# Casting the q, k, v weights from float32 a second time and storing them one cycle later

## The diff under test

The stores of the 12 tiles at the start are gone. For indices 8 to 11 (subtile 2) `load_wq` does nothing; instead GpSimd casts the tile from the float32 input into `wq_buf` once TensorE has used the slot, and SyncE stores it from there behind the same token. `load_wq` starts with index 12. The casts of the first gate and up tiles, and ScalarE's copies of held results into the third pair's place, no longer wait for stores of q, k, v tiles.

```diff
@@ wq_landed
+        elif idx < 3 * NPR:
+            eng.wait_ge(c_wq[9 + t], 16 * (idx - 2 * NPR + 2))
         else:
-            eng.wait_ge(s_wq[t], 16 * (idx - 2 * NPR + 1))
+            eng.wait_ge(s_wq[t], 16 * (idx - 3 * NPR + 1))
@@ wq_stored
-        eng.wait_ge(st_wq[i], 16)
+        eng.wait_ge(st_wqt[i % 3], 16 * (i // 3 + 1))
@@ SyncE
         def store_wq(i):
-            wq_landed(s, i // 3, i % 3)
-            s.dma_start(out=wq_s[i], in_=wq_home(i // 3, i % 3)).then_inc(
-                st_wq[i], 16)
+            wq_landed(s, 2 * NPR + i // 3, i % 3)
+            s.dma_start(out=wq_s[i],
+                        in_=wq_home(2 * NPR + i // 3, i % 3)).then_inc(
+                            st_wqt[i % 3], 16)
...
         def load_wq(idx, t):
             i = 3 * (idx % NPR) + t
+            if idx < 3 * NPR:
+                return
             wq_stored(s, i)
-            if idx == 2 * NPR:
+            if idx == 3 * NPR:
                 wq_stored(s, 9 + t)
...
-        for i in range(12):
-            store_wq(i)
         for n in range(NR0):
             store_ring(n)
...
                 if idx + 1 < NPR * NSG:
                     load_wq(idx + 1, "kqv".index(kind))
+                if 2 * NPR <= idx + 1 < 3 * NPR:
+                    store_wq(3 * (idx + 1 - 2 * NPR) + "kqv".index(kind))
@@ GpSimd, cast_gu
                 g.wait_ge(p_held, held_no("kqv"[M], a) + 1)
-                wq_stored(g, 3 * a + M)
@@ GpSimd, the cycles
+            if kind in ("k", "v", "q"):
+                idx = sg * NPR + a + 1
+                if 2 * NPR <= idx < 3 * NPR:
+                    t = "kqv".index(kind)
+                    g.wait_ge((p_k, p_q, p_v)[t], live(idx))
+                    if idx > 2 * NPR:
+                        wq_stored(g, 3 * (idx - 1 - 2 * NPR) + t)
+                    g.dma_start(out=wq_buf[:, t * 2048:(t + 1) * 2048],
+                                in_=wq_in[3 * (idx - 2 * NPR) + t]).then_inc(
+                                    c_wq[9 + t], 16)
@@ ScalarE, copies of held results
-                if n >= 6:
-                    wq_stored(s, 6 + "kqv".index(kind[1]))
```

More of the change, by code:

```diff
@@ L419, in build_nc @@
     s_fin = sem("s_fin")
-    st_wq = [sem(f"st_wq{i}") for i in range(12)]
+    st_wq = [sem(f"st_wq{i}") for i in range(6)]
+    st_wqt = [sem(f"st_wqt{i}") for i in range(3)]
     st_wg = [sem(f"st_wg{i}") for i in range(3)]
@@ L507, in gu_kept @@
         if early(M):
-            eng.wait_ge(st_wq[early_no(kind, M)], 32)
+            eng.wait_ge(st_wq[early_no(kind, M)], 16)
             return
@@ L806, in _ @@
         for kind, sg, a, b in steps("", PE_C0, PE_CY, PE_END):
-            if kind == "w":
+            if kind in ("k", "v", "q"):
[8 more added lines that the diff above has]
+                                    c_wq[9 + t], 16)
+            elif kind == "w":
                 for j in range(6 if sg == 0 and a == 0 else 0, NJ):
```

## The computation

```python
qkv = x @ w_qkv                       # x: 16 x 2048 x 1024
q, k, v = split(qkv);  q = elu(q) + 1;  k = elu(k) + 1
# per head, for two decays d: run(t) = d * run(t-1) + (k*v or k)(t)
out_f = q * run_kv_f / sum(q * run_k_f);  out_s = the same with the other decay
x = layernorm(x + concat(out_f, out_s) @ w_out)
h = silu(x @ w_gate.T / 127) * (x @ w_up.T / 127)     # hidden 3072, int32 weights
x = layernorm(x + h @ w_down.T / 127)
```

## Where the time went without the edit

| what | value |
|---|---|
| median of 3 runs | 1675.7 us (1675.25 to 1678.53) |
| profiled execution, its own time | 1672.64 us |
| its span (slowest core) | 1671.1 us |
| TensorE busy | 1600.4 us (96%) |
| VectorE busy | 914.1 us (55%) |
| ScalarE busy | 698.3 us (42%) |
| hardware queue (SyncE's transfers) | 242.34 MB, 49.1% of 16 engines |
| software queue (GpSimd's casts) | 54.54 MB, 18.1% of 16 engines |

### Profiler output for the unedited kernel

One profiled execution on the slowest core, in us unless ns is written; L12 is line 12 of the kernel. 1 busy time (PEld: TensorE's weight loads), 2 busy tenths in 40 slices (PEclk: granted clock), 3 DMA queues, 4 the chain that ended last, 5 costly groups with the idle time before them and its releaser, 6 DMA issues.

```text
span 1671.1 us, 23241 instructions; the slowest of 8 cores (1660.5 to 1671.1 us)
## 1 busy us (share of the span) xinstructions
PE 1600.4 (96%) x7394; PEld 721.5 (43%) x7394; DVE 914.1 (55%) x1166; ACT 698.3 (42%) x812; POOL 81.0 (5%) x148
## 2 busy tenths in 40 slices
PE   5788899999999999999999999999999999999998
PEld 2333344344444444444444444444444444444443
DVE  4986763457644566446735476355764556622212
ACT  3444653235623555136551265424562355511312
POOL 3011000201000000001000010000100000000000
PEclk9998999999999999999999999999999999999999
DMA  9999969997558575566665674665755645453831
GB/s 176 200 209 190 217 169 259 218 244 224 166 162 211 154 228 171 157 177 179 187 177 152 176 214 142 188 159 164 217 170 163 174 146 181 125 155 85 290 114 51
DMA packets 161448, 298.35 MB, mean 179 GB/s; under 512 B 67123, under 2 KB 67124, under 8 KB 161332
## 3 DMA queue, kind: packets, MB, share of 16 engines
q1 hardware_dynamic: 140596, 242.34, 49.1%
q0 software_dynamic: 20736, 54.54, 18.1%
HBM read 276.89 MB, written 46.14 MB: 193 GB/s over the span
## 4 chain that ended last, share of the span: by engine, by line
PE 83%; DMA 6%; ACT 6%; SPq 3%; issue 2%; POOL 0%; DVE 0%; ACTq 0%; DVEq 0%; POOLq 0%
PE C_ps L860 17%; PE D_ps L860 16%; PE A_ps L842 11%; PE C_ps L986 8%; PE D_ps L986 8%; PE B_ps L842 5%; PE C_ps L963 5%; PE D_ps L963 5%; DMA ring<-wq 3%; DMA ring<-wo 2%; ACT junk L1104 1%; ACT L1141 1%; SPq L571 1%; PE B_ps L923 1%; DMA ring<-wo_s 1%
## 5 line engine op out<-in xcount | busy, mean ns | idle before, releaser
L860 PE MATMUL C_ps<-y1T,wg_buf 128*128 128x512 bf16 x1488 | 351.9, 379 | 10.3 <-ACT sgb L1141 10.3
L860 PE MATMUL D_ps<-y1T,wu_buf 128*128 128x512 bf16 x1488 | 352.8, 380 | 0.0
L1281 DVE TENSOR_TENSOR hbuf<-D_ps,sgb 128x512 bf16<-128x512 f32 x192 | 130.8, 684 | 203.1 <-PE D_ps L860 109.5
L1141 ACT ACTIVATE sgb<-C_ps,cv_sb 128x512 bf16<-128x512 f32 x192 | 129.2, 687 | 248.4 <-PE C_ps L860 247.5
L860 PEld LDWEIGHTS C_ps<-y1T,wg_buf 128*128 128x128 bf16 x1488 | 144.5, 98 | 189.4 <-issue 17.3
L860 PEld LDWEIGHTS D_ps<-y1T,wu_buf 128*128 128x128 bf16 x1488 | 146.0, 98 | 176.8 <-issue 2.2
L1104 ACT ACTIVATE junk<-work,stat 128x1024 bf16<-128x1024 f32 x60 | 68.8, 1147 | 345.7 <-DVE stat L1262 218.0
L986 PE MATMUL C_ps<-ring,hbuf 128*128 128x512 bf16 x624 | 185.6, 379 | 0.0
L986 PE MATMUL D_ps<-ring,hbuf 128*128 128x512 bf16 x624 | 185.6, 379 | 0.0
L842 PE MATMUL A_ps<-xT,wq_buf 128*128 128x512 bf16 x800 | 182.1, 381 | 0.3 <-ACT ring L1059 0.3
L963 PE MATMUL C_ps<-ring,concat 128*128 128x512 bf16 x480 | 145.9, 386 | 13.0 <-DMA ring<-wo 9.8
(11 more groups left out here) (180 smaller groups left out, 1391.6 us busy)
## 6 DMA issues: line engine op xcount, KB each, us to landing
wg_buf<-wg_s SPq DMA_DIRECT2D x84, 512.0 KB, 4.2
wu_buf<-wu_s SPq DMA_DIRECT2D x84, 512.0 KB, 4.9
ring<-wd_s SPq DMA_DIRECT2D x150, 256.0 KB, 2.9
wq_buf<-wq_s SPq DMA_DIRECT2D x72, 512.0 KB, 3.5
ring<-wo_s SPq DMA_DIRECT2D x112, 256.0 KB, 3.1
out<-work POOLq DMA_DIRECT2D x28, 512.0 KB, 7.9
xy<-x POOLq DMA_DIRECT2D x32, 256.0 KB, 17.2
ring<-wd POOLq DMA_DIRECT2D x32, 256.0 KB, 11.7
```

The costliest lines, as they stand in the source:

```text
L860: m = t.matmul(ps[:, U % 2 * 512:U % 2 * 512 + 512], wbuf[:, woff + ki * 128:woff + (ki + 1) * 128], y1T[:, ki * ST:(ki + 1) * ST], start= ...
L1141: s.activation(sgb[U % 4][:], C_ps[:, U % 2 * 512:U % 2 * 512 + 512], AF.Silu, scale=cvap("inv127")).then_inc(a_sil, 1)
L1281: v.tensor_tensor(hbuf[:, a * ST:(a + 1) * ST], D_ps[:, U % 2 * 512:U % 2 * 512 + 512], sgb[U % 4][:], OP.mult).then_inc(v_h, 1)
```

## On the chip

New time over old: 1.0064, so slower.

The changed kernel is slower: 1688.16 us median (lowest 1684.11) against 1677.12 us for the kernel before in the same comparison, ratio 1.0064 with a 95% interval of 1.004 to 1.0089. In the profiled executions the eight cores take 1671.6 to 1683.0 us, before 1660.5 to 1671.1 us.

What follows compares the result with a forecast made beforehand. TensorE was taken to set the time in most of the kernel, transfers in two places: the first 150 us and near 304 us. A gain of 12 less 7 is 5 us, giving 1670.5 us, 8 times in 10 between 1660 and 1683.

Steps and rivals of the forecast that it cites:

- the front gains 10 to 14 us: First 150 us: without twelve stores (about 17 us of all engines), w_out casts land some 15 us earlier, gaining 10 to 14 us.
- 4 to 10 us for what comes later: Loss from a longer wait for the reloaded w_out tile near 304 us, its half clock and smaller waits behind it.
- that later on TensorE has hardly a transfer to wait for: After the wait near 304 us, TensorE waits for hardly any transfer, so most of the front's gain stays: 5 us.
- the held queue: Each second-cast tile's store holds SyncE's queue until its cast lands; the w_out reload of the 304 us wait stands behind one.
- the size of the transfers: Second casts cost 3.7 us of all engines per tile, 44 us for twelve, most between 165 and 400 us.
- The slower ending: Reloads delayed 20 us or more, the 304 us wait outgrows the front's gain, others follow: about 1684 us; slower 0.25.

## Review

### Why the prediction was wrong

The forecast was 1670.5 us, faster; the kernel took 1688.16 us against 1677.12 us, 1.0064 times as long (1.004 to 1.0089).

**The main cause.** The second casts of the q, k, v weights land late, and they and the stores behind them keep other transfers from coming any earlier or make them late, in a stretch where TensorE had waited for almost none. TensorE stood 6.0 us for the transposed x near 258 us, 7.8 us (3.2 before) for a reloaded w_out tile near 300 us and 10.0 us for a gate tile near 412 us, each with matmuls at half clock behind it. These three waits grew by 20.6 us (6.0, 4.6 and 10.0).

The kernel with the front's stores gone and nothing put back took 0.9934 times the time before (0.9917 to 0.9952), so the second half of the change costs 1.3%, twice what the first gives. Medians of the clean runs (all eight cores at a granted clock above 0.98) show which part costs what:

| kernel | clean runs | median, us |
|---|---|---|
| before, on two chips | 11 and 4 | 1668.9 and 1668.5 |
| front's stores gone, nothing put back | 3 | 1658.7 |
| the change | 3 | 1684.7 |
| the change, output stores and x casts issued behind the k, v, q casts of pair 3 | 5 | 1669.8 |
| the same, without the second casts and stores of pair 0 | 4 | 1664.3 |

Of the 26.0 us of the second half, 14.9 go with the place of the k cast of pair 3 behind four output stores and four x casts, and 5.5 with the second casts and stores of pair 0. The change may have run on a third chip, so these are rough; that TensorE loses 12.8 us near 412 us and 25.1 us in all in the trace of the change agrees. The same move of the output stores and x casts in the kernel before gave nothing (1671.1 for 1668.5 us), so it is the k cast that it helped. The other 5.6 us were not taken apart; with both pieces gone TensorE still waits up to 7.0 us for the reloaded w_out tile.

**Right: the front gains 10 to 14 us.** The prediction took the twelve stores as 17 us of transfers, the w_out casts as 15 us earlier, and the 9.8 us of waits with 3 us of half clock as the gain. The first gate unit starts 13.2 us earlier (152.28 for 165.45 us) and no wait for these casts is left. A kernel with the front's stores gone and nothing put back kept that gain to the end.

**Wrong: 4 to 10 us for what comes later.** This is the term that failed. From the first gate unit to the end, TensorE goes from 13.2 us ahead to 11.9 us behind: 25.1 us. Of these, 12.2 (from 13.2 to 1.0 ahead) are lost by 310 us and 12.8 more by 428 us. The wait that the term was put on, near 304 us, grew by 4.6 us, as forecast; the 6.0 us for the transposed x and the 10.0 us for the gate tile were in the sum only as smaller waits behind it.

Nor was the w_out reload slower than before: it landed at 304.29 us instead of 304.10, while TensorE came for it 4.5 us earlier; with the front's stores gone and nothing put back, SyncE issued it at 273.19 us instead of 285.73. A front that runs ahead gains only what the transfers behind it can follow.

**Wrong: that later on TensorE has hardly a transfer to wait for.** That was read from the waits of the kernel before, which has none for a transfer after 310 us. An absent wait says nothing of how much room there was. The k cast of pair 3 was issued at 387.81 us behind four output stores and four x casts and took 23.38 us, and the gate tile reloaded behind its store landed 10.0 us after TensorE had come to need it. Counted at 3.7 us of all engines, as the prediction did, a cast looks cheap; its time to landing, 6.3 to 23.4 us with a median of 11.3, is what TensorE meets.

**Half right: the held queue.** SyncE was held as foreseen, 135.6 us in eight waits, and the hold is a link of the wait at 412 us: the store of the late k tile kept SyncE from issuing the gate reload until 411.76 us. But the hold is not the whole price. With the stores moved to places where they held SyncE only 19.7 us, the time was 1.0071 times that before (1.005 to 1.0093), in clean runs a median of 1680.3 us, 4.5 us less than the change. TensorE still waited 20.6 us, for casts of gate weights, for a w_out tile and for the k weights themselves, which landed 34.86 us after their issue. What the hold costs by itself stays open, since the later stores held GpSimd's casts for 26.7 us.

**Roughly right: the size of the transfers.** The forecast was 44 us of all engines for twelve casts. The software queue went from 18.1% of 1671.1 us to 21.1% of 1683.0 us, 53 us more; against another execution with the transfers of the kernel before (19.0% of 1678.3 us) it is 36 us more. The hardware queue went from 49.1% to 48.7%, about 1 us less although it moved 6.3 MB less; in the runs that move as much as the change it lies between 805 and 833 us, so what the dropped reloads gave back is not shown.

**The slower ending** that the prediction named (a wait near 304 us that outgrows the front's gain, others in the second cycle, 1684 us) is close to what came in time; in place, the wait near 304 us grew by only 4.6 us and two others carried the rest. It was priced at one chance in four because the front's gain had rows behind it and the losses had only the prediction's own guess of the room.

### What to carry to other kernels

When a transfer is moved from a crowded place to a later one, look up what stands ahead of it in its queue there and when its data is needed, and price it by its time to landing, not by its share of the engines. A stretch without waits in the trace may have no room at all: before a gain of 13 us is booked, see how late the transfers in the stretch behind it could come. And the time that a queue is held is not its price: of 135.6 us, undoing most of the hold gave some 4.5 us back, while the casts that it had waited for were as late as ever and the moved stores held another engine.

### What the runs showed that was not expected

With SyncE let go earlier, the DMA transposes were slower. In the changed kernel the four transposes of x were issued from 248.18 us; with the late stores from 223.69 us, while casts of gate, up and q weights were under way. The stretch from 225 to 245 us of the changed kernel and of the one with late stores (the last two numbers are the engines' busy share and GB/s), each with the median landing times of its transfers issued from 205 to 270 us:

```profile
225.00:245.00 20.00, 20.00 (x94) 9.05 (x93) 9.74 (x11) 15.45 (x16) 2.63 (x5) 1.00 1.03 204
```

```profile
wg_buf<-wg POOLq DMA_DIRECT2D x3, 512.0 KB, 12.4
...
xT<-xy SPq DMA_TRANSPOSE x4, 4.3
```

```profile
225.00:245.00 20.00, 16.73 (x78) 7.38 (x76) 10.97 (x12) 15.46 (x17) 2.11 (x4) 1.00 1.21 102
```

```profile
wg_buf<-wg POOLq DMA_DIRECT2D x3, 512.0 KB, 22.1
...
xT<-xy SPq DMA_TRANSPOSE x4, 23.0
```

A transpose took 23.0 us to land instead of 4.3 and a gate cast 22.1 instead of 12.4, and the core moved 102 GB/s instead of 204 with its engines no less busy (1.21 for 1.03). All eight cores show it (87 to 147 GB/s, in the changed kernel 188 to 209). An early issue alone does not do it: with the front's stores gone and nothing put back, the transposes were issued from 226.15 us, next to casts of gate and up weights but behind fourteen w_out reloads, and landed in a median of 6.3 us at 214 GB/s. What slowed both kinds of transfer was not tried by itself.
